# Attention scores as 64-row products of both heads side by side, taken from the projection tiles instead of DMA-built stacks

**Profile.** How to read it: one execution, slowest core, us unless ns; L and a number is a source line. 1 busy time by engine, 2 the same in 40 slices (tenths; PEclk the granted TensorE clock), 3 DMA queues, 4 the chain that set the end, 5 groups by cost and what they waited for, 6 DMA issues and landing times.

```text
span 240.9 us, 6222 instructions; the slowest of 8 cores (238.1 to 240.9 us)
## 1 busy us (share of the span) xinstructions
PE 226.2 (94%) x2447; PEld 122.0 (51%) x2447; DVE 182.0 (76%) x344; ACT 147.1 (61%) x251; POOL 173.2 (72%) x176
## 2 busy tenths in 40 slices
PE   8898898799999999999999999999899998899794
PEld 2334544364656565556465555555555675444341
DVE  7599668797888778787878898787798547457453
ACT  2766575467867576757656565867464665449330
POOL 5469567489878788878789979677676984385471
PEclk9999999999999999999999999999999999999999
DMA  6665249352525253433243332323242000000011
GB/s 122 186 140 121 58 96 257 79 121 63 116 70 119 62 111 88 94 74 83 44 93 68 66 72 61 72 64 84 50 87 48 3 3 1 3 0 0 0 44 44
DMA packets 19195, 17.87 MB, mean 74 GB/s; under 512 B 3424, under 2 KB 17376, under 8 KB 19168
## 3 DMA queue, kind: packets, MB, share of 16 engines
q1 hardware_dynamic: 18432, 17.21, 31.5%
q10 hardware_dynamic: 736, 0.29, 0.5%
HBM read 4.35 MB, written 0.52 MB: 20 GB/s over the span
## 4 chain that ended last, share of the span: by engine, by line
PE 65%; SPq 15%; DVE 8%; ACT 4%; DMA 4%; issue 2%; DVEq 0%; ACTq 0%
SPq L233 14%; PE ps_s L950 8%; PE ps_s L945 7%; PE ps_z L813 5%; PE ps_o L837 4%; PE ps_m L773 4%; PE ps_o L838 4%; PE ps_o L839 4%; DMA stack<-mrow 4%; PE ps_m L777 3%; PE ps_m L774 3%; PE ps_o L890 3%; DVE mx L569 2%; PE ps_m L845 2%; PE ps_s L777 2%
## 5 line engine op out<-in xcount | busy, mean ns | idle before, releaser
L318 POOL TENSOR_TENSOR p_lo<-p 128x512 bf16<-128x512 f32 x126 | 129.0, 1041 | 38.7 <-ACT p L429 38.4
L429 ACT ACTIVATE p<-ps_s 128x512 f32<-128x512 f32 x128 | 76.4, 597 | 43.6 <-PE ps_s L950 37.4
L569 DVE TENSOR_REDUCE mx<-ps_z 128x2 f32<-128x1024 f32 x60 | 73.3, 1222 | 20.7 <-PE ps_z L813 20.5
L837 PE MATMUL ps_o<-vt,p 128*128 128x65 bf16 x512 | 59.8, 193 | 1.2 <-DVE o_sb L591 0.9
L838 PE MATMUL ps_o<-vt,p 128*128 128x64 bf16 x512 | 59.9, 195 | 0.0
L839 PE MATMUL ps_o<-vt,p_lo 128*128 128x65 bf16 x512 | 59.5, 192 | 0.0
L837 PEld LDWEIGHTS ps_o<-vt,p 128*128 128x128 bf16 x512 | 48.3, 97 | 15.8 <-DVE o_sb L591 2.4
L838 PEld LDWEIGHTS ps_o<-vt,p 128*128 128x128 bf16 x512 | 47.9, 98 | 12.1
L950 PE MATMUL ps_s<-stack 65*128 65x512 bf16 x128 | 48.8, 381 | 2.7 <-DMA stack<-mrow 2.5
L945 PE MATMUL ps_s<-stack 128*128 128x512 bf16 x128 | 48.4, 378 | 0.0
L839 PEld LDWEIGHTS ps_o<-vt,p_lo 128*128 128x128 bf16 x512 | 48.0, 99 | 0.0
(11 more groups left out here) (159 smaller groups left out, 347.3 us busy)
## 6 DMA issues: line engine op xcount, KB each, us to landing
stack<-h_stage SPq DMA_DIRECT2D x32, 128.0 KB, 2.5
stack<-l_stage SPq DMA_DIRECT2D x64, 64.0 KB, 2.1
stack<-h_stage SPq DMA_DIRECT2D x62, 64.0 KB, 2.0
w<-w SPq DMA_DIRECT2D x12, 256.0 KB, 5.6
x1T<-yT SPq DMA_DIRECT2D x1, 512.0 KB, 4.9
outT<-o_st SPq DMA_DIRECT2D x4, 128.0 KB, 1.8
y_tok<-y SPq DMA_DIRECT2D x1, 256.0 KB, 5.4
stack<-mrow SPq DMA_DIRECT2D x14, 2.0 KB
```

What stands on the lines that cost most here:

```text
L318: nc.gpsimd.tensor_tensor(p_lo[:, h, kc, :], p32[:, h, kc, :], p_hi(h, kc), ALU.subtract).then_inc(S["plo_ok"], 1)
L429: act.activation(p32[:, h, kc, :], ps_s[:, s % 2, :], ACT.Exp, scale=SCALE).then_inc(S["exp_ok"], 1)
L569: nc.vector.tensor_reduce(mx[:, x % 2, :, t], ps_z[:, :, :], AX.X, ALU.max).then_inc(S["max_ok"], 1)
L837: mm(d, ph, vh, start=(kc == 0 and t == 0), stop=False, skip_group_check=True)
```

**Old kernel.**

- median of 3 runs: 245.38 us (243.64 to 245.46)
- profiled execution: 243.17 us, span of its slowest core 240.9 us
- spans of the 8 cores: 238.1 to 240.9 us
- TensorE / VectorE / GpSimd / ScalarE busy: 94% / 76% / 72% / 61% of the span
- TensorE's granted clock: full in all 40 slices
- bytes on the hardware DMA queue of the stacks and weights: 17.21 MB

**Reference program.**

```python
def layer(x):                       # x: (16, 512, 128) float32
    n = layernorm(x)
    q, k, v = n @ Wq.T + bq, n @ Wk.T + bk, n @ Wv.T + bv      # 16 heads of 64
    att = softmax(einsum('bhqd,bhkd->bhqk', q, k) / sqrt(64))
    x = x + einsum('bhqk,bhkd->bhqd', att, v) @ Wo.T + bo
    t = layernorm(x)
    gate = top4(softmax(t @ router_w.T))                        # of 16 routed experts
    return x + sum(gelu(t @ up_s) @ down_s) + sum(gate * gelu(t @ up_r) @ down_r)
```

**Change tried.** The tile `stack` and its DMAs go. From pair 1 on, the scores of both heads for the same keys are made together: three products of 64 rows for each head (rows 0 to 63 are head 0, rows 64 to 127 head 1) and one that subtracts the maxima, the two heads alternating, each into its own bank of ps_s. Units then go (head 0, kc), (head 1, kc), and both banks must have been read before a new block of keys. In pair 0 a unit is three 64-row products of one head, and the maxima are subtracted as before. h_stage and l_stage get a third buffer. The maxima's rows go to a tile of their own, by two DMAs. The maxima's scores follow the scores of a block directly where their step is even. The turning of the maxima moves from step 18 to 12 and V's projection from 10 to 14, so that their order in the shared bank of ps_m turns round. Places of other steps move, and the last up(0) goes in among the last V products.

```diff
-PE_AT = dict(proj_k=2, proj_q=8, proj_v=10, turn_max=18, turn_o=17, prep=23, wo=23)
-MAX_AT = {0: (1, 2), 2: (1, 3), 5: (2, 0), 7: (2, 1)}
-ACT_AT = dict(gate_row=0, hi_k=1, w_hi=0, hi_q=6, v_hi=8, o_hi=12, rexp=1, ln=3, ln_hi=0)
-DVE_AT = dict(acc=0, rden0=4, lo_k=2, norm0=7, lo_q=8, v=10, rden1=9, norm1=9, row=13, o_lo=13, gates0=2,
+PE_AT = dict(proj_k=2, proj_q=8, proj_v=14, turn_max=12, turn_o=17, prep=24, wo=23)
+MAX_AT = {0: (1, 2), 2: (1, 3), 4: (2, 0), 6: (2, 1)}
+ACT_AT = dict(gate_row=0, hi_k=3, w_hi=0, hi_q=7, v_hi=11, o_hi=12, rexp=1, ln=3, ln_hi=0)
+DVE_AT = dict(acc=0, rden0=6, lo_k=4, norm0=7, lo_q=8, v=11, rden1=7, norm1=8, row=8, o_lo=12, gates0=2,
...
-        stack = sb("stack", [P, 4, 8, N], BF16)
+        h_stage = sb("h_stage", [P, 3, 2, N], BF16)
+        l_stage = sb("l_stage", [P, 3, 2, N], BF16)
+        top_row = sb("top_row", [P, P], BF16)
+        mrows = sb("mrows", [P, 2, N], BF16)
...
+        def unit(x, s):
+            return (s // NB, s % NB) if x == 0 else (s % 2, s // 2)
...
-            stack_in(0, (("hi", 0), ("lo", 0), ("lo", 1)), (0,))
-            stack_in(0, PARTS, (1,))
-            stack_in(1, PARTS, (0, 1))
             for x in range(X):
-                if x + 2 < X:
-                    stack_in(x + 2, PARTS, (0, 1))
...
+            def products(x, h, kc, keys, queries, start):
+                mm(ps_s[:, (kc if x == 0 else h) % 2, :], half(keys, x, 0, h)[:, kc * P:(kc + 1) * P], half(queries, x, 1, h),
+                   start=start, stop=False, skip_group_check=(x == 0))
+            def first_unit(h, kc):
...
+                products(0, h, kc, h_stage, h_stage, True)
+                products(0, h, kc, l_stage, h_stage, False)
+                products(0, h, kc, h_stage, l_stage, False)
+                less_first_maxima(h, ps_s[:, kc % 2, :]).then_inc(S["scores"], 1)
+            def both_heads(x, kc):
+                pe.wait_ge(S["exp_ok"], x * 8 + 2 * kc)
+                if kc == 0:
+                    pe.wait_ge(S["lo_ok"], 2 * x + 2)
+                for keys, queries in ((h_stage, h_stage), (l_stage, h_stage), (h_stage, l_stage)):
+                    for h in range(2):
+                        products(x, h, kc, keys, queries, keys is h_stage and queries is h_stage)
+                if kc == 0:
+                    pe.wait_ge(S["mrow_in"], x * 32)
+                for h in range(2):
+                    rows = slice(h * DH, (h + 1) * DH)
+                    mm(ps_s[:, h, :], top_row[rows, :], mrows[rows, x % 2, :], start=False, stop=True).then_inc(S["scores"], 1)
...
-                        if x * 8 + s >= 2:
-                            pe.wait_ge(S["exp_ok"], x * 8 + s - 1)
-                        if kc == 0:
-                            pe.wait_ge(stacked[x % 2][h], (x // 2 + 1) * STK)
...
-                    if step == 1 and s in max_steps(x):
+                    if step == (1 if x == 0 or s % 2 else 0) and s in max_steps(x):
...
                     if at == place["proj_v"] and g + 1 < VG:
-                        pe.wait_ge(S["mrow_ok"], max(x, 1))
+                        pe.wait_ge(S["mrow_ok"], x + 1)
                         project_v(g + 1, x % 4)
```

More of the change, by code:

```diff
@@ L41 @@
 FIRST_MAX_AT = {2: (1, 0), 3: (1, 1), 4: (1, 2), 5: (1, 3), 7: (2, 0)}
-SECOND_MAX_AT = {0: (1, 1), 1: (1, 2), 3: (1, 3), 5: (2, 0), 7: (2, 1)}
+SECOND_MAX_AT = {0: (1, 1), 1: (1, 2), 3: (1, 3), 4: (2, 0), 6: (2, 1)}
 PE_FIRST_V = {9: 2, 10: 3}
@@ L117, in preln_layer @@
         nT_lo = sb("nT_lo", [P, 2 * B, N], BF16)
-        stack = sb("stack", [P, 4, 8, N], BF16)
-        KA0, KB0, KB1, KA1, QA0, QA1, QB0, QB1 = range(8)
+        h_stage = sb("h_stage", [P, 3, 2, N], BF16)
+        l_stage = sb("l_stage", [P, 3, 2, N], BF16)
+        top_row = sb("top_row", [P, P], BF16)
+        mrows = sb("mrows", [P, 2, N], BF16)
         xw = sb("xw", [P, NB, D], F32)
@@ L133, in preln_layer @@
         gateT = sb("gateT", [P, B, N], BF16)
-        h_stage = sb("h_stage", [P, 2, 2, N], BF16)
-        l_stage = sb("l_stage", [P, 2, 2, N], BF16)
         vt = sb("vt", [P, 2, NB, H // 2, 2 * DH + 1], BF16)
@@ L159, in preln_layer @@
         names = """ident selz gate_zero w_hi_ok w_lo_ok w_lo_pool warm_ok b_in rw_in rw_ok bv_ok b_turned b_out_ok
-            ones_ok ones_pool pinit var_ok ln_chain rstd_ok shift_ok xn_first xn_dve xn_ok xT xT_hi_ok xT_lo_ok x1T_in
+            rows_zero rows_ok pinit var_ok ln_chain rstd_ok shift_ok xn_first xn_dve xn_ok xT xT_hi_ok xT_lo_ok x1T_in
             proj hi_ok lo_ok vproj vhi_ok vlo_ok smax max_ok mT mrow_ok mrow_in smax0 max0_ok neg_ok first32
@@ L167, in preln_layer, with place_of, half @@
         w_in = [sem(f"w_in{k}") for k in range(len(groups))]
-        stacked = [[sem(f"stacked{i}_{h}") for h in range(2)] for i in range(2)]
-        STK = 5 * 16
+        def place_of(x, h, kc):
+            return 8 * x + (h * NB + kc if x == 0 else 2 * kc + h)
+        def unit(x, s):
+            return (s // NB, s % NB) if x == 0 else (s % 2, s // 2)
+        def half(t, x, which, h):
+            return t[h * DH:(h + 1) * DH, x % 3, which, :]
         def proj_bank(x, which):
@@ L194, in v_bank, with row_place @@
             return (ps_m[:, 0, :], ps_m[:, 1, :], ps_o[:, 0, :], ps_o[:, 1, :])[kc] if g == 0 else ps_m[:, 1, :]
[L196 to L207, removed]
+        def row_place(x, h):
+            return mrows[h * DH:h * DH + 1, x % 2, :].rearrange("o (t q) -> o t q", q=P)
         def max_steps(x):
@@ L225, in _ @@
                 load_w(k)
[L228 to L235, removed]
             def max_row(x):
+                sp.wait_ge(S["rows_ok"], 2)
                 sp.wait_ge(S["mrow_ok"], x)
-                sp.dma_start(row_place(x), mrow[:, :]).then_inc(S["mrow_in"], 16)
-            stack_in(0, (("hi", 0), ("lo", 0), ("lo", 1)), (0,))
-            stack_in(0, PARTS, (1,))
-            stack_in(1, PARTS, (0, 1))
+                for h in range(2):
+                    sp.dma_start(row_place(x, h), mrow[h * NB:(h + 1) * NB, :]).then_inc(S["mrow_in"], 16)
             for x in range(X):
-                if x + 2 < X:
-                    stack_in(x + 2, PARTS, (0, 1))
-                if 0 < x < X - 1:
-                    max_row(x + 1)
                 if x == 0:
@@ L254, in _ @@
                     load_w(EARLY + 2 + x)
+                if x + 1 < X:
+                    max_row(x + 1)
             for b in range(B):
@@ L273, in _ @@
             pool.wait_ge(S["ident"], 2)
-            nc.gpsimd.memset(stack[DH:DH + 1, 1:4, KB0:KB1 + 1, :], 1.0).then_inc(S["ones_pool"], 1)
-            pool.wait_ge(S["ones_pool"], 1)
+            nc.gpsimd.memset(mrows[:, :, :], 0.0)
+            nc.gpsimd.memset(top_row[:, :], 0.0).then_inc(S["rows_zero"], 1)
+            pool.wait_ge(S["rows_zero"], 1)
+            for h in range(2):
+                nc.gpsimd.memset(top_row[h * DH:h * DH + 1, :], 1.0).then_inc(S["rows_ok"], 1)
+            pool.wait_ge(S["rows_ok"], 2)
             def rstd_of(n):
@@ L313, in _ @@
                 for s in range(8):
-                    h, kc = s // 4, s % 4
+                    h, kc = unit(x, s)
                     if x == X - 1 and s in DVE_P_LO:
@@ L353, in hi_part @@
                 col = x % PAIRS + (PAIRS if which == 0 else 0)
-                act.activation(h_stage[:, x % 2, which, :], proj_bank(x, which), ACT.Identity, bias=b_col[:, col:col + 1]).then_inc(S["hi_ok"], 1)
+                act.activation(h_stage[:, x % 3, which, :], proj_bank(x, which), ACT.Identity, bias=b_col[:, col:col + 1]).then_inc(S["hi_ok"], 1)
             def v_hi(g, kc):
@@ L388, in first_norm @@
                                    bias=ln[:, 3, t:t + 1]).then_inc(S[("xn_first", "xn_ok")[t]], 1)
[L390 to L393, removed]
             def second_pair(which):
@@ L407, in _ @@
             hi_part(0, 1)
-            first_stack()
             second_pair(0)
@@ L422, in _ @@
                     s = at // 2
-                    h, kc = s // 4, s % 4
-                    c, e = x * 8 + s, 2 * x + h
+                    h, kc = unit(x, s)
+                    c = x * 8 + s
                     if at % 2 == 1:
                         act.wait_ge(S["scores"], c + 1)
-                        if kc == 0 and e >= 2:
-                            act.wait_ge(S["pv"], e - 1)
+                        if x > 0:
+                            act.wait_ge(S["pv"], place_of(x - 1, h, kc) + 1)
                         act.activation(p32[:, h, kc, :], ps_s[:, s % 2, :], ACT.Exp, scale=SCALE).then_inc(S["exp_ok"], 1)
@@ L432, in _ @@
                     if at == place["hi_k"] and x + 2 < X:
[L433 to L437, removed]
+                        if x == 0:
                             act.wait_ge(S["hi_ok"], 4)
@@ L443, in _ @@
                         if g > 0:
-                            act.wait_ge(S["pv"], g * 8)
+                            act.wait_ge(S["pv"], g * 8 * NB)
                         v_hi(g + 1, x % 4)
@@ L447, in _ @@
```

(128 more changed lines are left out.)

2 lines of the change are left out of this document (removed).

**Forecast.** TensorE was taken to bound the pairs. The sum was 245.4 - 3.5 us of waits gone + 4 to 5.5 us of costs, about 247 us; predicted 247.0 us, range 241.5 to 251.5.

**Effect.** The kernel now needs 1.9% more time.

| | before | changed |
|---|---|---|
| median (4 runs each) | 244.66 us (243.64 to 245.46) | 248.44 us (248.37 to 248.86) |
| ratio, 95% interval | | 1.0193 [1.0154, 1.0231] |
| slowest core of the profiled run | 240.9 us | 246.4 us |
| median core of the profiled run | 238.8 us | 245.1 us |

The kernel became 1.9% slower; the forecast was 247.0 us, 0.7% slower, with the result inside the range.

A forecast was written before the change was run, and what follows sets the result against it.

The forecast's parts named there:

- The products come out even from pair 2 on: TensorE's score products: a block of keys with its maxima takes 1.31 us before and 1.30 us after.
- 3.5 us to be won from the DMA waits: TensorE's waiting on the DMA queue goes: 2.5 us before the 65-row product, 3.5 us with what follows from it.
- The 2.5 us before the 65-row product: TensorE's wait on the DMA queue before that product, released by the row of maxima; 2.5 us, expected to go.
- VectorE: sized at 0.5 us: V's projection waiting on the turned maxima may add 0.5 us.
- Pair 0 costs 2 us after what VectorE hides: Three single 64-row products and two shape changes replace two products: 3.4 us over 8 units, perhaps 1.4 hidden, so 2 us.
- The last two pairs cost 3 us by the paired banks: TensorE has only V products there, about 1.7 us per block; some 0.8 us x 8 less output work, about 3 us.
- The forecast's loop of 2.5 us per block: From pair 1, banks filled and freed together: scores 1.1, start 0.2, two exponentials 1.2 us, about 2.5 us per block.
- the 4 us of costs that it settled on: Costs over the whole kernel, taken as 4 us, below their sum because TensorE has other work at several places.

**Why the prediction was wrong in size and right in direction.**

The main cause of the measured loss is that the new schedule keeps TensorE waiting for VectorE's results and, in the last pair, for both of a block's exponentials, where the old one did not; the products themselves came out even from pair 2 on. Two edits of the schedule alone, one entry of the table of maxima in pair 1 and two more banks in the last pair, took the changed kernel from 248.4 to 246.1 us, 2.4 of the 3.8 us that it had lost, and its median core from 245.1 to 243.1 us. On the two undisturbed cores compared, the losing pairs add up as: pairs 1, 2 and 10, where TensorE waits for VectorE, 3.4 us, the longer pair 0 1.5, the last two pairs 2.2.

Two terms of the sum failed: the gain from the DMA waits was taken too large, and VectorE's cost too small. Step by step:

- **The products come out even from pair 2 on: right.** The forecast had 1.31 us for a block with its maxima before and 1.30 after. Pair 3 took 11.92 and 11.93 us, pair 8 11.41 and 11.37. Side by side, two 64-row products start every 0.22 us. A change of shape costs about 0.10 us on either side (in the kernel before, 0.32 us from the 65-row product's start to the 64-row pair's and 0.33 on to the next full product, against 0.22). Within the changed kernel's run of five pairs no start is later than 0.22 us after the one before, and behind it the next product starts after 0.31. The Trainium skill, TensorEngine Tiling (Array Packing), section Tiling Modes, says that changing the tiling mode drains the engine; by that rule the gaps stand only at the ends of a run of 64-row products, and the trace agrees.
- **3.5 us to be won from the DMA waits: failed; pairs 5 to 9 and 12 won 1.4 us on the core compared and 0.3 to 1.5 over the eight cores.** The 2.5 us before the 65-row product were the slowest core's, the only one that the page shows. The same wait on two cores of the kernel before, from the waits of core 3 (the slowest) and core 0 (total, times, longest):

```profile
PE ps_s L950 <- DMA stack<-mrow: 2.5, 4, 1.4
```
```profile
PE ps_s L950 <- DMA stack<-mrow: 0.7, 1, 0.7
```

  Six of the other seven cores had 0.6 to 1.0 us, one 1.5. On the undisturbed core compared (core 6) the win was 0.8 us in pair 12, where that wait had stood, and 0.4 us in pair 5. The slowest core of before was 2.1 us behind the median core, pair 1 taking 13.9 us on it and 12.4 to 13.4 elsewhere. This spread is part of why the timed loss (3.8 us) is smaller than the loss of the profiled median core (238.8 to 245.1 us, 6.3 us): in 20 further timed runs of the kernel before, the slowest core ended 2.3 us behind the median core (the median of the 20), and in the four of the changed kernel 1.2 to 2.0. The median core ended at 239.8 us in those 20 runs, 1.0 us later than in the profiled one.
- **VectorE: sized at 0.5 us, measured 3.4 us in pairs 1, 2 and 10; the largest error.** The forecast thought only of V's projection behind the turned maxima. In pair 1 the turning now stands six steps earlier, and the maximum that it needs was scored just one step ahead; a reduction takes 1.2 us, and TensorE waited 0.94 us. Scored one unit earlier, pair 1 took 12.4 us, as before the change. In pairs 2 and 10 the layernorm statistics (0.86, 0.38 us and more) now stand ahead of k's low part; TensorE waited 0.70 us for that and 0.52 us for the maxima's row. With the statistics moved to the end of the pair these pairs took 11.4 us, and the next ones 1.2 us more: VectorE's work did not fit there either, and the kernel gained nothing (its median core at 245.3 us).
- **Pair 0 costs 2 us after what VectorE hides: about right, 1.5 us.** With one product less per unit, pair 0 took 0.63 us less, out of 1.5 us of work that it was spared; waits for VectorE took the rest.
- **The last two pairs cost 3 us by the paired banks: 2.2 us, and the cause holds for one of them.** The forecast's loop of 2.5 us per block was 2.22 us. In the last pair, giving every second block banks of its own brought 7.8 to 7.0 us (6.7 before the change), of which the stretch behind it gave back 0.3. Pair 14 did not react to that in its last block (10.17 us both times). There TensorE waited 0.48 us for the maximum that the turning needs and 0.12 for an exponential, against 0.10 us of idle time in the whole pair before. With the turning put back to its old step the pair took 9.85 us, so 0.3 of its 1.1 us come from the earlier turning. The rest I can only argue: two of its four blocks have no maxima to join their run, and so pay for two changes of shape that the kernel before did not have, an estimated 0.4 us at 0.10 each.
- **Was the order of V and the turning to blame? No.** Put back, with VectorE's step for V placed well, the kernel took 250.0 us, 1.6 more than as changed; placed badly, 254.1 us.
- **The clock was no term of the forecast, and it costs both kernels.** On the changed kernel's slowest core the stretch behind the last exponential took 41.5 us, on the other seven 39.8 to 40.0: 1.6 us. TensorE's granted clock on that core, from the busy time by stretch (the column of 0.84 and 0.59 is the clock):

```profile
209.00:212.00 3.00, 2.09 (x9) 0.89 (x9) 0.69 (x1) 1.19 (x2) 0.00 (x0) 0.84 0.00 0
212.00:215.00 3.00, 3.00 (x9) 1.10 (x8) 0.85 (x2) 0.60 (x1) 0.08 (x1) 0.59 0.00 0
```

  It fell to the lower of its two levels (1.2 against 2.4 GHz) for some 3 us: full products started every 0.43 us in place of 0.22. Just ahead of its fall TensorE had stood idle for 0.93 and 0.86 us, waiting for VectorE's last normalising and o's low part. But all eight cores had these two waits, and only this one lost its clock, so the cause stays open. Each of the four runs of the changed kernel had one or two cores at a mean clock of 0.990 or 0.991, and one of them was the slowest. The kernel before was not free of it: in 13 of its 20 further runs one to three cores were at 0.990 to 0.993. So the clock does not explain the loss.

The error in the sum: instead of 3.5 won and 4 to 5.5 lost, an undisturbed core won about 1.4 (pairs 5 to 9 and 12) and lost 7.1 in six pairs; the two cores compared also began their first exponential 0.6 us apart, which lies within the spread of the cores of either kernel. The forecast's own addition was loose too: with the 4 us of costs that it settled on, it comes to 245.9 us, and the 247.0 us that it gave needs 5.1 us.

**What to carry to other kernels.**

A wait read from the page of the slowest core is that core's wait; before it enters the sum as a gain, look at it on the other cores, since the time may fall only to theirs. When a schedule moves a consumer earlier, count for each result that it needs what the engine that makes it has queued ahead: one entry in a table was worth 1.5 us here, and one badly placed step of VectorE 4 us over the kernel. Two units joined into one block free their banks together; here that lengthened the last pair, where TensorE has little else to do while two exponentials run.

**What the runs showed of the hardware that was not expected.**

From pair 1 to pair 15 the 64-row products of the two heads, two at a time in alternation, started every 0.21 to 0.23 us per two, with their weight loads hidden. In the profiled run of the changed kernel the granted clock of one core fell to its lower level for some 3 us, right after two waits of 0.9 us, 2.2 us apart, behind the last pair. It cost that core 1.6 us, while seven cores with the same waits kept their clock. In the kernel with the two places relieved no core of the profiled run had a mean clock under 0.997, but four of its ten timed runs had one core at 0.990 or 0.991.
